# The loop of TensorE in the point-cloud layers: eight rounds of four steps, or four rounds of eight

**Profile.** One profiled execution on the slowest core, in us unless ns is written; L12 is line 12 of the kernel. 1 busy time (PEld: TensorE's weight loads), 2 busy tenths in 40 slices (PEclk: granted clock), 3 DMA queues, 4 the chain that ended last, 5 costly groups with the idle time before them and its releaser, 6 DMA issues. The chain is left out here.

```text
span 984.5 us, 36036 instructions
## 1 busy us (share of the span) xinstructions
PE 920.2 (93%) x15278; PEld 699.1 (71%) x15279; DVE 739.0 (75%) x1974; ACT 405.9 (41%) x722; POOL 441.4 (45%) x410
## 2 busy tenths in 40 slices
PE   5899899999999999999978899989979999999998
PEld 2799879696969697865975566657956666665695
DVE  7698748956666484887977899996879999996410
ACT  6343414141423333211355566664355555553010
POOL 1101212630212212020098899980499999986000
PEclk9999999999999999999998899999999999999999
DMA  9998787877888796566247666672366555661660
GB/s 364 408 408 303 262 326 270 317 294 278 307 303 308 256 326 245 196 259 257 101 80 130 124 143 144 149 141 64 103 116 133 126 125 127 129 129 44 263 251 22
DMA packets 148971, 205.03 MB, mean 208 GB/s; under 512 B 99409, under 2 KB 101137, under 8 KB 148498
## 3 DMA queue, kind: packets, MB, share of 16 engines
q1 hardware_dynamic: 55058, 172.06, 49.3%
q10 hardware_dynamic: 91392, 23.34, 14.5%
q0 software_dynamic: 2432, 8.42, 2.3%
HBM read 154.45 MB, written 1.61 MB: 159 GB/s over the span
## 5 line engine op out<-in xcount | busy, mean ns | idle before, releaser
L546 PEld LDWEIGHTS ps<-hT,ring 128*128 128x128 f32 x2304 | 258.1, 192 | 6.7 <-issue 5.7
L546 PE MATMUL ps<-hT,ring 128*128 128x128 f32 x2304 | 260.0, 275 | 0.8 <-ACT xc L692 0.8
L1622 PE MATMUL ps<-PT,ring 128*64 128x120 f16 x2752 | 99.1, 224 | 25.3 <-DMA PT<-P_turned 14.9
L1622 PEld LDWEIGHTS ps<-PT,ring 128*64 128x64 f16 x2752 | 86.1, 112 | 36.1 <-issue 20.6
L1790 ACT CAST PP<-S 128x480 f16<-128x480 f32 x86 | 67.0, 779 | 98.2 <-POOL S L2071 96.3
L978 POOL TENSOR_TENSOR y_y<-y_z,sgate 128x512 f32<-128x512 f32 x16 | 20.0, 1271 | 193.2 <-DVE y_z L909 193.2
L579 PE MATMUL ps<-wt,y_n 128*128 128x512 f32 x224 | 99.4, 596 | 1.5 <-DVE xs L901 1.5
L2071 POOL TENSOR_TENSOR S<-S,den 128x480 f32<-128x480 f32 x86 | 86.3, 1003 | 18.8 <-DVE den L1943 18.5
L808 DVE SCALAR_TENSOR_TENSOR xc<-xpad,parg,xc 128x128 f32<-128x128 f32 x192 | 59.3, 373 | 42.2 <-ACT xc L692 41.0
L2079 POOL TENSOR_TENSOR PP<-S,PP 128x360 f16<-128x360 f32 (+1 forms) x86 | 87.5, 1017 | 6.3 <-ACT PP L1790 6.3
L1782 ACT COPY OT<-ps 128x960 f32<-128x960 f32 x86 | 81.5, 948 | 15.5 <-PE ps L1622 15.5
(11 more groups left out here) (330 smaller groups left out, 1499.2 us busy)
## 6 DMA issues: line engine op xcount, KB each, us to landing
ring<-in_w_in SPq DMA_DIRECT2D x36, 2048.0 KB, 9.5
wt<-in_w_out SPq DMA_DIRECT2D x14, 2048.0 KB, 7.9
PT<-P_turned SPq DMA_DIRECT2D x332, 64.0 KB
ring<-in_w SPq DMA_DIRECT2D x8, 1024.0 KB, 12.6
ctx_chunks<-in_ctx SPq DMA_DIRECT2D x4, 1024.0 KB, 8.8
krow<-keys_scratch POOLq DMA_DIRECT2D x8, 512.0 KB, 7.6
mchunk<-in_mask_t POOLq DMA_DIRECT2D x8, 512.0 KB, 8.8
ring<-in_w_out SPq DMA_DIRECT2D x2, 2048.0 KB, 8.2
```

The source lines that it names most:

```text
L546: mm = nc.tensor.matmul(ps[:, bank, j * T:(j + 1) * T], weights[:, j, kc * P:(kc + 1) * P], k.hT[:, kc, :], start=kc == 0, stop=kc == KC - 1)
L1622: mm = nc.tensor.matmul(ps[half, out_bank(it) + slot // 4, at:at + 4 * ROWS], XR[:, slot, half], PT[:, :, r * SLOTS + slot, 0:ROWS, part], ...
```

**Old kernel.**

| | us |
|---|---|
| median of 3 runs | 988.04 (984.28 to 988.9) |
| the profiled execution, its own time | 986.18 |
| its span, first to last instruction | 984.5 |
| layer 1 of the cloud, steps 0 to the end of draining on TensorE | 498.6 to 676.4 |
| of it the loop, steps 8 to 39 | 530.7 to 650.9 |
| layer 2, the same | 710.7 to 903.4 |
| of it the loop, steps 8 to 39 | 741.5 to 874.8 |

**Task.**

```python
x = x + L0_xattn(layernorm(x), ctx)      # quantised product
x = x + L0_attn(layernorm(x), ...)       # state-space mixer, 128 heads
x = x + L0_ffn(layernorm(x), ...)        # dense product and LoRA experts
x = x + L1_xattn(ctx, layernorm(x), ...) # point cloud, two layers
x = x + L1_attn(layernorm(x), ...)       # block-masked linear
x = x + L1_ffn(layernorm(x), ...)        # gated feed-forward
```

```python
scores = einsum('bihd,bjhd->bhij', qh, qh) / sqrt(64)
out = einsum('bhij,bjhd->bihd', softmax(scores), qh)
h1 = einsum('oc,bnkc->bonk', W_conv1, out @ W_lin.T + b_lin)
feats1 = lrelu(instance_norm(h1)).max(axis=-1)
```

**Modification.** The loop body is doubled. It holds eight steps where it held four, and the loop makes four rounds where it made eight. Steps 0 to 7 and 40 to 42 stay written out, and `PHASES`, which sets the buffers, stays 4. The same matmuls run with the same operands in the same order. The program of TensorE grows by four steps in each layer.

```diff
-FIRST = 2 * PHASES
+BODY = 2 * PHASES
+FIRST = BODY
...
             walk(body, 0, FIRST)
-            with eng.Fori(FIRST // PHASES, (STEPS - LAST) // PHASES) as four:
-                for ph in range(PHASES):
-                    body(four * PHASES + ph, lambda lag, ph=ph: (four * PHASES + (ph - lag), (ph - lag) % PHASES))
+            with eng.Fori(FIRST // BODY, (STEPS - LAST) // BODY) as turn:
+                for at in range(BODY):
+                    body(turn * BODY + at, lambda lag, at=at: (turn * BODY + (at - lag), (at - lag) % PHASES))
             walk(body, STEPS - LAST)
```

**Estimate beforehand.** POOL and DVE set layer 1's step, PE layer 2's. Refetch waits of 7.2 and 7.1 us, less 0.2 for saved jumps, add 14.1 to the profiled 986.18: 1000.3 us, range 984.5 to 1013.

**After the run.** The edit cost 1.3% of the run time.

The changed kernel takes 1000.2 us, the median of 4 runs (996.94 to 1002.59); the kernel before, run beside it, 988.38 us (4 runs, 984.28 to 988.9). The ratio is 1.0134, with a 95% interval from 1.0099 to 1.0168: some 12 to 13 us slower. The profiled execution of the changed kernel is the fastest of its four, 996.94 us with a span of 995.3, so what it shows is 10.8 us more than the 984.5 of before; the further 3 us of the median have no trace.

The account below looks back on a forecast made before the run.

Parts of the forecast that it names:

- six jumps at 2.4 us: Three jumps back in each layer's loop: PE loses 2.4 us each, 7.2 in layer 1 and 7.1 in layer 2.
- The count of instructions, the edges: Eight-step loops on PE: 1795 instructions in layer 1, 1716 in layer 2, ending 85 and 10 behind a block edge.
- the ninth block behind the loop: Each layer's loop touches eight blocks; entering the eighth orders a ninth, from behind the loop.
- The second stop: At the next block edge, 174 or 170 instructions behind each jump, if everything is refetched: 2.05 us more.
- The wait at the jump: At each remaining jump: fetch 3.65 us, branch 0.21 and the ninth block still under way, together 4.96 us.
- The only block for which there is no room: At each jump the ninth block drives out just the oldest, where the branch leads; one block is refetched, chance 0.40.
- my third case: All eight blocks of both loops are fetched in every round, with two waits a jump: 1012 to 1025 us, chance 0.17.
- Each now waits: All three remaining jumps in each layer wait for their block, 2.4 us each in layer 1, 2.36 in layer 2.
- The absorbed 0.8 us: Layer 1's loop: of PE's 3.2 us standstill, 0.8 is absorbed because DVE takes scores later than they are ready.
- Faster, 0.05: Layer 2's steps five to eight lose a register instruction, freeing 0.18 us each: 2.9 to 5.8 us gained, 980.4, chance 0.05.

Follow-up runs that it names:

- the two kernels with 90 and 93 matmuls: Changed kernel with 90 or 93 tiny matmuls put ahead of TensorE's first product, shifting its program: 991.26 us with 90, 994.05 us with 93.
- the first experiment: Changed kernel with 38 tiny matmuls (76 instructions) put at the start of TensorE's program: 1040.58 us, ratio 1.0511.

**Why the prediction was right in its number, and where not.**

The forecast of 1000.3 met the median of 1000.2 by luck: it had too many stops, each too cheap. The sum has six jumps at 2.4 us, 14.1 in all, on top of the traced execution; the trace after shows one jump that stops, and is 10.8 us longer.

- *The program.* The count of instructions, the edges and the ninth block behind the loop were right. The second stop falls where the next edge was counted: in layer 1 behind 2, 64 and 19 matmuls, which with their loads are 170 instructions (174 counted), and with 76 of padding in layer 2 behind 2 and 46, which are 96 (94 counted). Every kernel that wants nine blocks refetched somewhere; where eight are wanted (layer 2 of the two kernels with 90 and 93 matmuls) or six at most (the loops of four), none did.
- *The store.* The runs show eight blocks held: in layer 2 of the changed kernel none comes from 786 to 886 us, three rounds of eight blocks. A body of fewer than 2048 instructions need not fit, though: the 1795 of layer 1 were refetched at least once at every place tried, the 1716 of layer 2 at some places. The Trainium skill, "Runtime: NRT & Kernel Launch", section "Instruction fetch mechanics", gives PE a first-in-first-out store of 2048 instructions in blocks of 256, which is eight blocks; the runs agree on the eight, and can't tell whether it is first in, first out. Its sentence that there are only two lines, which it works out from 32 KiB, does not hold for PE: the same runs contradict it, as the old loops did.
- *The wait at the jump.* Forecast 4.96 us for the branch, the fetch and the ninth block ahead of it; the branch measured 5.40, 5.31, 5.29 and 5.14 in the four layer-1 loops with 85 or fewer instructions behind the edge, 4.74 to 4.94 with 86 in layer 2. With 140 and 161 it is 3.6 to 4.7; I take it that the ninth, ordered earlier, is less in the way. The term was right to within half a microsecond.
- *"The only block for which there is no room"* is the step that failed. The whole round is fetched again, nine blocks for each jump that stops and not two; as I read it, the returning block drives out the next, and so on. The mechanism was that of my third case, to which I gave 0.17, and its price fits: for layer 2 it had 2.36 + 2.05 + some 2 for the half clock, 6.4 a jump; measured 2.66, 2.19, and 7.0 in all (8.1 with the loop of eight in layer 2 alone). In layer 1 it is 6 to 11 us. It is 6.3 and 6.5 in the two kernels with 93 and 90 matmuls, where the next edge lies 244 and 250 instructions on and no second stop shows in the two steps behind the jump. It is 9.6 and 11.0 where it lies 174 on and both stops show. Waits for late turned blocks join in: 4.6 us in sum before, 8.8 in the changed kernel, 11.9 with all three rounds refetched. That they are late because of the refetch was not tested by itself.
- *"Each now waits", six times,* failed too: in the traced run it was one jump of six. At the other five no ninth block came. Six at the true price would have been some 50 us, as the first experiment shows.
- *The absorbed 0.8 us* of layer 1 is not to be seen beside the rest.
- *Faster, 0.05.* Looped steps of the changed kernel stay at 4.15 in layer 2, so a plain wait instead of one register instruction frees nothing that shows. The size of the rival was about right all the same: without any register instructions the 32 steps gain 4.3 us (forecast 5.8).

What stays open: why the ninth block is ordered at some jumps and not at others. In layer 1, with 85 or 15 instructions behind the edge, three traces agree: not at the end of the first round, which was fetched; at the end of the second, which was not; not at the end of the third, which was refetched. With 9 it was only the third jump. In layer 2, 10 behind the edge gave none, 86 gave all three. Distance seems to matter, but it is not the only thing: up to 85 behind, the ninth never came at the end of a round that had itself just been fetched.

**What to carry to other kernels.**

Count the blocks of instructions that a hardware loop touches, and add the one behind its end: PE held eight of 256 here, and a ninth cost 6 to 11 us for each round that it made the engine fetch again. Whether a longer body fits depends on where earlier code places it, so that an edit elsewhere, even one that makes the program shorter, can turn the cost on; the shorter body, six blocks at most, was not refetched at any of the places tried. Writing the steps out paid in layer 2, where PE is the bound and a block lasts 4.8 us against some 3.65 for its fetch. In layer 1, where POOL and DVE set the step and a block lasts 4.3, PE starved now and then in the one trace, and with both layers written out nothing was gained: compare the two times before choosing.

**What the runs showed of the hardware that I had not expected.**

- The stall stands in the trace as the duration of the branch itself (5402 ns against 215), while the label at the matmul behind it can name another engine (POOL here).
- 76 instructions of padding, ahead of all the work, made the changed kernel some 40 us slower. By its place alone, layer 2's loop of eight cost nothing (133.50 us) or 24 us (157.70).
- Behind each refetching jump of layer 2 the clock fell too. In the kernel with the loop of eight in layer 2 alone it was granted at 0.50 from 778.6 to 785.4 us, 1.2 GHz, and the linear part took 2.81 us there where it takes 1.77:

```profile
778.60:785.40 6.80, 5.13 (x82) 3.49 (x82) 2.81 (x5) 1.54 (x3) 1.57 (x3) 0.50 0.26 51
...
783.32 2.81 PE L1649 MATMUL ps<-OT,WN 128*128 128x480 f32 x4
```
